# Moving a modulation projection from TensorE to ScalarE and GpSimd, and reordering the v products, in a two-layer linear-attention kernel

## What was changed

TensorE keeps only part 1 (four chunks) of layer one's film scale half. ScalarE scales the other chunks in place and GpSimd adds them up: four chunks in layer one, eight in layer two. The slot that part 0 of layer one's film held now takes layer two's Wv (before: its Wk) and is free when GpSimd has added. The copy of the film rows by VectorE becomes an addition in layer one and goes in layer two. In layer two GpSimd also adds the output bias to x. The v products of tiles 1 and 2 move around the turn of the k maxima. Warm-up matmuls go from 15 + 6 to 13 + 3 ahead of the first transposes. Layer one's q and output biases are loaded already spread, 256 KB each, instead of being spread by TensorE.

```diff
 RAW_PARTS = {("weights", 0, K): 0, ("weights", 0, V): 1, ("weights", 0, Q): 2, ("film", 0, 0): 3, ("film", 0, 1): 4,
-             ("film", 0, 2): 0, ("film", 0, 3): 1, ("weights", 1, K): 3, ("weights", 1, V): 4, ("weights", 0, O): 2,
+             ("film", 0, 2): 0, ("film", 0, 3): 1, ("weights", 1, K): 4, ("weights", 1, V): 3, ("weights", 0, O): 2,
...
+FILM_ON_ACT = (CHUNKS, EMB_CHUNKS)
+FILM_ON_PE = (1,)
-WARM_UP = (15, 6, 4)
+WARM_UP = (13, 3, 4)
...
-                    if kind_before == "film" and part_before < 2:
-                        sp.wait_ge(film_used, 2 * layer_before + part_before + 1)
+                    if (kind_before, part_before) == ("film", 0):
+                        sp.wait_ge(film_gathered, gathered(0))
+                    elif (kind_before, part_before) == ("film", 1):
+                        sp.wait_ge(film_used, len(FILM_ON_PE))
...
+                if RAW_ORDER[n] == ("film", 0, 2):
+                    sp.dma_start(bias_spread[:, 0, :], a["q_bias_0"]).then_inc(q_bias_loaded, 16)
+                    sp.dma_start(bias_spread[:, 1, :], a["out_bias_0"]).then_inc(out_bias_loaded, 16)
...
 # attention, TensorE
-                pe.wait_ge(k_exp_ready, nth(layer, TILES - 1))
-                pe.wait_ge(v_ready, nth(layer, TILES - 2))
+                pe.wait_ge(v_ready, nth(layer, 1))
...
+                    pe.wait_ge(k_exp_ready, nth(layer, t))
+                    if t >= TILES - 2:
                         pe.wait_ge(v_ready, nth(layer, t))
...
 # order of TensorE
-                    film_part(layer, 0)          # both layers
...
+                project_v(layer, 1)
+                if layer:
                     turn_k_max(layer)
-                project_v(layer, 1)
+                    project_v(layer, 2)
                 shift_k(layer)
                 if layer == 0:
-                    spread_bias(0)
                     film_part(layer, 1)
-                project_v(layer, 2)
-                if layer == 0:
-                    spread_bias(1)
+                    project_v(layer, 2)
                 project_v(layer, 3)
-                if layer:
-                    film_part(layer, 1)
                 attention(layer)
...
 # VectorE
-            def copy_film(layer):
-                dve.wait_ge(film_used, 2 * (layer + 1))
-                dve.tensor_copy(film_scale_rows[:, :], film_scale_psum.rearrange("p c n -> p (c n)"))\
-                   .then_inc(film_copied, 1)
+            def copy_film():
+                of_pe = film_scale_psum.rearrange("p c n -> p (c n)")
+                dve.wait_ge(film_used, len(FILM_ON_PE))
+                dve.wait_ge(film_gathered, gathered(0))
+                dve.tensor_tensor(film_scale_rows[:, :], film_scale_rows[:, :], of_pe, ALU.add).then_inc(film_copied, 1)
...
 # ScalarE
+            def weigh_film(layer, chunks):
+
+                for c in chunks:
+                    slot, loaded, count = raw_slot("film", layer, c // CHUNKS)
+                    chunk = slot[:, c % CHUNKS, :]
+                    if c % CHUNKS == 0:
+                        act.wait_ge(emb_cols_ready, 1)
+                        act.wait_ge(loaded, count)
+                    act.activation(chunk, chunk, ACT.Copy, scale=emb_cols[:, c, 0:1]).then_inc(film_scaled, 1)
...
                 mask_v(layer, 0)
+                weigh_film(layer, range(CHUNKS))
                 mask_v(layer, 1)
+                if layer:
+                    weigh_film(layer, range(CHUNKS, EMB_CHUNKS))
+                    mask_v(layer, 2)
...
 # GpSimd
+            def gather_film(layer):
+
+                for c in range(1, FILM_ON_ACT[layer]):
+                    done = gathered(layer) - (FILM_ON_ACT[layer] - 1) + c - 1
+                    first, second = (raw_slot("film", layer, n // CHUNKS)[0][:, n % CHUNKS, :] for n in (0, c))
+                    pool.wait_ge(film_scaled, sum(FILM_ON_ACT[:layer]) + c + 1)
...
+                    pool.tensor_tensor(film_scale_rows[:, :], first, second, ALU.add).then_inc(film_gathered, 1)
...
                     low_weights(layer, Q)
+                gather_film(layer)
                 if layer == 0:
                     low_weights(1, K)
                     low_weights(1, V)
                 if layer:
+                    for t in range(TILES):
+                        bias_residual(t)
                     pool.wait_ge(att_ready, layer + 1)
                     low_weights(layer, O)
```

More of the change, by code:

```diff
@@ L53 @@
 Y_STRIDE = 256
-WARM_UP = (15, 6, 4)
+WARM_UP = (13, 3, 4)
 EARLY, MIDDLE, LATE = 2, CHUNKS, 2 * CHUNKS
 BIASED = [(Q, 0), (O, 0), (Q, 1), (O, 1)]
-BIAS_LOW_ROW = P // 2
 BIAS_V_COLS = sum(CHUNKS * DIM // h for h in HEADS)
@@ L107, in build_program @@
         params = sb("params", [P, LAYERS, PARAMS])
-        bias_rows = q[:, 1, :]
-        bias_split = sb("bias_split", [P, DIM], F32R)
-        bias_selector = sb("bias_selector", [P, 2, P], F32R)
         bias_spread = sb("bias_spread", [P, 2, DIM])
@@ L156, in build_program @@
         k_turned_psum = psum_t[:, 1, :, :]
-        bias_spread_psum = psum_t[:, 1, :, :].rearrange("p c n -> p (c n)")
         idle = q[:, 0, 0:P]
@@ L199, in build_program @@
         bias_v_loaded = sem("bias_v_loaded")
-        bias_rows_zero, bias_rows_loaded = sem("bias_rows_zero"), sem("bias_rows_loaded")
         q_bias_loaded, out_bias_loaded = sem("q_bias_loaded"), sem("out_bias_loaded")
-        bias_split_step, bias_selector_ready = sem("bias_split_step"), sem("bias_selector_ready")
-        bias_spread_done, bias_copied = sem("bias_spread_done"), sem("bias_copied")
         q_seeded, res_biased = sem("q_seeded"), sem("res_biased")
@@ L212, in build_program @@
             sem("masks_step"), sem("mask_turned"), sem("mask_most_ready"), sem("mask_spread"), sem("mask_top_step"))
-        (emb_cols_zero, emb_cols_ready, film_used, film_weighted, film_copied, film_turned, film_summed, film_added,
-         film_step) = (
-            sem("emb_cols_zero"), sem("emb_cols_ready"), sem("film_used"), sem("film_weighted"), sem("film_copied"),
+        (emb_cols_zero, emb_cols_ready, film_used, film_scaled, film_gathered, film_weighted, film_copied, film_turned,
+         film_summed, film_added, film_step) = (
+            sem("emb_cols_zero"), sem("emb_cols_ready"), sem("film_used"), sem("film_scaled"), sem("film_gathered"),
+            sem("film_weighted"), sem("film_copied"),
             sem("film_turned"),
@@ L280, in gated_low, with gathered @@
             return (TILES - 1) * layer + t if t else layer + 1
+        def gathered(layer):
+            return sum(max(n - 1, 0) for n in FILM_ON_ACT[:layer + 1])
         def raw_slot(kind, layer, part):
@@ L342, in _ @@
                     sp.dma_start(bias_v[:, :], a["bias_v"]).then_inc(bias_v_loaded, 16)
-                    sp.wait_ge(bias_rows_zero, 1)
-                    for row in (0, BIAS_LOW_ROW):
-                        sp.dma_start(bias_rows[row:row + 2, :], a["bias_rows_0"]).then_inc(bias_rows_loaded, 16)
+                if RAW_ORDER[n] == ("film", 0, 2):
+                    sp.dma_start(bias_spread[:, 0, :], a["q_bias_0"]).then_inc(q_bias_loaded, 16)
+                    sp.dma_start(bias_spread[:, 1, :], a["out_bias_0"]).then_inc(out_bias_loaded, 16)
                 if RAW_ORDER[n] == ("weights", 1, Q):
@@ L419, in turn_q @@
                     pe.wait_ge(film_added, 2 * layer + 1)
-                elif layer == 0:
-                    pe.wait_ge(bias_copied, 2)
                 if t == TILES - 1:
@@ L491, in attention @@
                 width = DIM // HEADS[layer]
-                pe.wait_ge(k_exp_ready, nth(layer, TILES - 1))
-                pe.wait_ge(v_ready, nth(layer, TILES - 2))
+                pe.wait_ge(v_ready, nth(layer, 1))
                 pe.wait_ge(v_masks_ready, 2 * (layer + 1))
                 for t in range(TILES):
-                    if t == TILES - 1:
+                    pe.wait_ge(k_exp_ready, nth(layer, t))
+                    if t >= TILES - 2:
                         pe.wait_ge(v_ready, nth(layer, t))
@@ L520, in film_part @@
                 slot, loaded, count = raw_slot("film", layer, part)
-                if part == 0:
+                if part == FILM_ON_PE[0]:
                     pe.wait_ge(xT_scaled, CHUNKS * nth(layer, TILES - 1))
@@ L526, in film_part @@
                     mm = pe.matmul(film_scale_psum[c * QUAD:(c + 1) * QUAD].rearrange("p c n -> p (c n)"),
-                                   emb_cols[:, part * CHUNKS + c, :], slot[:, c, :], start=part == 0, stop=part == 1)
+                                   emb_cols[:, part * CHUNKS + c, :], slot[:, c, :],
+                                   start=part == FILM_ON_PE[0], stop=part == FILM_ON_PE[-1])
                 mm.then_inc(film_used, 1)
             def turn_film(layer):
-                pe.wait_ge(film_copied, layer + 1)
+                if layer:
+                    pe.wait_ge(film_gathered, gathered(1))
+                else:
```

(51 more changed lines are left out.)

## The program it belongs to

```python
def layer(x, emb, src_mask):                       # layer one: H = 16
    xn = _layernorm(x, norm_scale, norm_bias)
    q = xn @ Wq + bq; k = xn @ Wk + bk; v = xn @ Wv + bv
    k = jnp.where(mask, -jnp.inf, k); v = jnp.where(mask, 0.0, v)
    q = jax.nn.softmax(q, axis=-1)                 # over a head's width
    k = jax.nn.softmax(k, axis=2)                  # over the sequence
    attn = jnp.einsum('bhse,bhsd->bhed', k, v)
    y = jnp.einsum('bhtd,bhed->bhte', q, attn)
    emb_out = jax.nn.silu(emb) @ film_emb_W + film_emb_b      # 1024 -> 2 x 512
    scale, shift = jnp.split(emb_out, 2, axis=-1)
    h = _layernorm(y, film_norm_scale, film_norm_bias) * (1.0 + scale[:, None, :]) + shift[:, None, :]
    return x + jax.nn.silu(h) @ film_out_W + film_out_b
```

## Baseline

| what | value |
|---|---|
| time, median of 3 runs | 138.63 us (138.57 to 138.74) |
| the profiled execution | 138.65 us, span 136.9 us |
| PE, DVE, ACT, POOL busy | 94%, 72%, 58%, 52% of the span |
| chain that ended last | PE 78%, ACT 7%, DVE 6%, POOL 6% |
| first `normed` of VectorE | starts at 5.79 us, 0.55 us long |
| the two bias-spreading matmuls, L552, in the chain | 0.22 us each |
| load of layer two's Wv issued | at 34.27 us |
| one chunk on ACT (L971), on POOL (L1156) | about 0.62 us, about 1.3 us |

### Its profile

One profiled execution on the slowest core, in us unless ns is written; L12 is line 12 of the kernel. 1 busy time (PEld: TensorE's weight loads), 2 busy tenths in 40 slices (PEclk: granted clock), 3 DMA queues, 4 the chain that ended last, 5 costly groups with the idle time before them and its releaser, 6 DMA issues.

```text
span 136.9 us, 2386 instructions; the slowest of 8 cores (135.4 to 136.9 us)
## 1 busy us (share of the span) xinstructions
PE 128.4 (94%) x867; PEld 105.8 (77%) x867; DVE 98.3 (72%) x204; ACT 79.8 (58%) x160; POOL 70.5 (52%) x98
## 2 busy tenths in 40 slices
PE   6997999999999999878999999999999999798992
PEld 6994777865888899765787888778778899576791
DVE  0449875569997877899879855479946867899531
ACT  4139279925569577546764779608490542744920
POOL 7647386979307999861656314910006932014530
PEclk9999999999999999999999999999999999999999
DMA  4899999769653979508991000016000000000323
GB/s 99 241 284 301 308 320 354 302 220 318 182 220 120 249 289 219 204 0 263 280 316 65 0 0 0 0 41 271 0 0 7 0 0 0 0 0 0 118 87 106
DMA packets 5059, 19.79 MB, mean 145 GB/s; under 512 B 1076, under 2 KB 1460, under 8 KB 3128
## 3 DMA queue, kind: packets, MB, share of 16 engines
q1 hardware_dynamic: 5048, 19.64, 45.3%
HBM read 18.59 MB, written 1.05 MB: 144 GB/s over the span
## 4 chain that ended last, share of the span: by engine, by line
PE 78%; ACT 7%; DVE 6%; POOL 6%; issue 1%
PE psum_w L386 40%; PE psum_k L386 13%; PE psum_t L393 7%; PE psum_k L558 6%; ACT turned L1039 3%; PE psum_k L514 3%; PE psum_t L526 3%; PE psum_k L501 2%; POOL w_low_k L1156 2%; POOL turned_low L1150 2%; ACT turned L983 2%; POOL x_rstd L1136 1%; ACT turned_high L1045 1%; PE psum_k L457 1%; DVE normed L639 1%
## 5 line engine op out<-in xcount | busy, mean ns | idle before, releaser
L983 ACT ACTIVATE turned<-psum_t,params 128x128 f32<-128x128 f32 x32 | 12.1, 460 | 10.9 <-PE psum_t L393 7.7
L1156 POOL TENSOR_TENSOR w_low_o<-raw_weights,w_high_o 128x512 fp32r<-128x512 f32 x8 | 10.4, 1326 | 14.2 <-DVE att L770 14.2
L1039 ACT ACTIVATE turned<-psum_t,film_shift,film_scale 128x128 f32<-128x128 f32 x32 | 12.1, 458 | 7.8 <-PE psum_t L393 7.8
L1156 POOL TENSOR_TENSOR w_low_q<-raw_weights,w_high_q 128x512 fp32r<-128x512 f32 x8 | 11.5, 1465 | 5.8 <-ACT w_high_q L971 5.0
L1156 POOL TENSOR_TENSOR w_low_k<-raw_weights,w_high_k 128x512 fp32r<-128x512 f32 x7 | 9.7, 1412 | 9.2 <-ACT w_high_k L971 6.2
L791 DVE SCALAR_TENSOR_TENSOR film_shift_rows<-raw_weights,emb_cols,film_shift_rows 128x512 f32<-128x512 f32 x14 | 14.1, 1008 | 0.5
L996 ACT ACTIVATE v<-psum_w,v_mask 128x512 f32<-128x512 f32 x8 | 5.5, 692 | 13.2 <-PE psum_w L386 13.2
L1028 ACT ACTIVATE q<-q 128x512 f32<-128x512 f32 x8 | 5.1, 633 | 12.9 <-DVE q L746 12.9
L1141 POOL TENSOR_TENSOR y_rstd<-y_var,minus_half 128x1 f32<-128x1 f32 x8 | 4.5, 559 | 15.1 <-DVE y_var L835 15.1
L1156 POOL TENSOR_TENSOR w_low_v<-raw_weights,w_high_v 128x512 fp32r<-128x512 f32 x8 | 10.5, 1333 | 1.2 <-ACT w_high_v L971 1.1
L386 PE MATMUL psum_k<-w_high_k,turned_high 128*128 128x512 f32 x32 | 10.2, 406 | 0.4 <-DVE w_high_k L660 0.3
(11 more groups left out here) (137 smaller groups left out, 326.2 us busy)
## 6 DMA issues: line engine op xcount, KB each, us to landing
raw_weights<-in_L_cond_film_emb_W SPq DMA_DIRECT2D x4, 1024.0 KB, 13.5
raw_weights<-in_L_cond_W_emb SPq DMA_DIRECT2D x4, 1024.0 KB, 9.3
raw_weights<-in_L_cond_Wv SPq DMA_DIRECT2D x2, 1024.0 KB, 7.2
raw_weights<-in_L_cond_Wq SPq DMA_DIRECT2D x2, 1024.0 KB, 11.3
x_rows<-in_x SPq DMA_DIRECT2D x4, 256.0 KB, 5.7
raw_weights<-in_L_cond_Wk SPq DMA_DIRECT2D x4, 256.0 KB, 5.2
raw_weights<-in_L_cond_Wk SPq DMA_DIRECT2D x1, 1024.0 KB, 6.9
raw_weights<-in_L_cond_film_out_W SPq DMA_DIRECT2D x1, 1024.0 KB, 7.5
```

Of the source, the lines that this page charges most:

```text
L983: act.activation(turned[:, t, c, :], first_xT(c) if first else psum_t[:, turn_bank(t), c, :], ACT.Identity, scale=params[:, layer, LN_SCAL ...
L1039: act.activation(turned[:, t, c, :], psum_t[:, turn_bank(t), c, :], ACT.Silu, scale=film_scale[:, layer, c:c + 1], bias=film_shift[:, laye ...
L1156: pool.tensor_tensor(w_low[m][:, c, :], slot[:, c, :], w_high[m][:, c, :], ALU.subtract)\
```

## Timing with the edit

The edit cost 7.1% of the run time.

The kernel after the change takes 148.73 us (median of 4 runs, 148.1 to 153.74), the one before 138.60 us beside it (138.54 to 138.74). The ratio is 1.0711, with a 95% interval of 1.0687 to 1.0735. The profiled execution took 148.19 us, with a span of 146.4 us on its slowest core, against 136.9 before. The later runs were on two other chips, where most cores had a lower granted clock than here (0.96 to 0.99 against 1.0 for the kernel before). That kernel took 141.62 us on the second chip and 142.38 us on the third; the kernel after ran again on the third alone, in 148.18 us. So experiments are compared with runs on their own chip.

What follows compares the result with a forecast made beforehand. TensorE was taken to bound the kernel where the change acts. Layer one was to end 1.2 us later and layer two to give 2.0 us back, -0.8 us in all: 137.8 us, range 135.6 to 139.3.

Steps and rivals of the forecast that it cites:

- TensorE bounds, so what it loses counts in full unless another engine is waited for.: On the last-ending chain, 19 to 54 and 74 to 115 us: work taken from TensorE counts in full, unless another engine binds.
- Fewer warm-up matmuls at the start give 1.5 us.: At the start: 16 warm-ups instead of 21 end about 1.8 us earlier; VectorE passes on some 1.5 us.
- Layer two keeps its 2.0 us, since GpSimd's sums end long before they are needed.: Layer two: film parts of 1.00 and 0.99 us go; GpSimd's added work ends near 104 us, so 2.0 us are kept.
- Wv, whose slot the sums now hold, comes late and delays the first exponential of q in layer one.: Layer one: Wv issued about 38.2 us, there at 45.1; exponential done at 47.9 instead of 45.95, TensorE waits some 3 us.
- VectorE would be ready by then.: Layer one, not stated in the prediction: it had only ScalarE's cast of Wv ahead of q's first exponential, done at 47.9.
- The strongest way to a slower kernel, 139.3 us, was longer sums and a longer load.: Sums of 1.6 us each beside a busy VectorE and Wv landing in 7.5 us cost 1.5 us more; slower had chance 0.20.

## Review

### Why the prediction was wrong

The main cause: the film sums given to GpSimd read SBUF while VectorE works there too, and the two engines held each other up; and in layer one VectorE's queue now waits for the last of these sums. So the first q of each layer came late. TensorE lost its place as the one limit: it waited 6.1 us in layer one and 1.4 + 2.1 us in layer two, and went on at half clock. With the film halves back on TensorE, the loads of Wk and Wv back in their old order and all else of the change kept, the kernel took 0.9941 times the time of the one before, so the film move carries the whole loss: on one chip 5.1 us for layer one's part and 2.3 us for layer two's. In layer two the cause is the reading itself, since fills that only write took it away. In layer one it is mostly the order: VectorE's addition of the film rows waits for the last sum, and the four bias additions behind it then run beside GpSimd's low parts of Wk, in 6.12 us instead of 2.49.

The two traces give the sum, in spans: TensorE reached its wait in layer one 1.8 us early (0.3 of it from the start, the rest the film part and the two spreading matmuls that it no longer has) and then waited 6.1 us, so that the first q was turned 4.3 us later than before; about 1.6 us more until the first k product of layer two; in layer two 2.0 us of film matmuls gone against 1.4 us of waiting for the diagonals; 2.1 us of waiting for the first q; and 2.1 us more to the end. Together 9.5 us, from 136.9 to 146.4.

Point by point:

- *TensorE bounds, so what it loses counts in full unless another engine is waited for.* The condition held the answer. TensorE's film work did go, but VectorE's queue took over, on the slowest core with a late load close behind.
- *Fewer warm-up matmuls at the start give 1.5 us.* They gave 0.3 on the slowest core. The first transposes came 1.25 us earlier (7.37 instead of 8.62 us), but the order of VectorE puts the second tile of x ahead of the first casts, and that tile came at 8.33 us instead of 6.99. I took its arrival as fixed; why it was late is not shown. On the other seven cores that tile came earlier, and the median core gained 0.8 us (VectorE's maximum over the mask started at 21.9 us instead of 22.7).
- *Layer two keeps its 2.0 us, since GpSimd's sums end long before they are needed.* This is the step that failed worst. The sums did end early, at 105.65 us, 6.6 us before TensorE turned the film rows. What they did to VectorE had been put at nothing. Five weighted additions took 8.40 us instead of 3.97, two steps of the k shift 1.12 and 1.71 us instead of 0.16 and 0.69, and a scaling with one tensor as input 1.50 us instead of 0.48. With the sums replaced by fills of at least the same length, which read nothing, all of them were as short as before. The Trainium skill, "SBUF — State Buffer", section "Who interferes with whom", says that an instruction of VectorE with two SBUF inputs contends with one of GpSimd that reads SBUF, not with one that only writes. The traces agree: 0.79 us for one addition alone (3.97 / 5), 1.68 beside a sum (8.40 / 5). They also show that the wait does not shrink with the instruction: four additions of just four columns took 2.26 us beside GpSimd's low parts of Wk against 0.37 where GpSimd was idle.
- *Wv, whose slot the sums now hold, comes late and delays the first exponential of q in layer one.* It came late, by more than forecast on the slowest core: the load was issued at 40.02 us (forecast 38.2), was there at 46.86 (forecast 45.1), and its cast ended at 49.04; with the exponential behind it that is 49.7 where I had 47.9. (The forecast's own terms give an issue at 37.9 us and a wait of 4 us for TensorE, not 38.2 and 3; this moves the forecast by 0.3 us at most.) But on none of the eight cores was this what the exponential waited for.
- *VectorE would be ready by then.* Not written down, and wrong: its addition of the film rows waits for the last sum, and the four bias additions behind it then met GpSimd's low parts of Wk and took 6.12 us instead of 2.49. So on the slowest core the exponential came at 50.45 to 51.08 us, and on every core it waited for VectorE's q, for 1.4 to 4.2 us after Wv had been cast. Narrowing these additions to four columns gave only 0.8 us, as on the slowest core Wv then held ScalarE until 49.8 us; a core with an early Wv ended in that run at 140.7 us, against 145.5 on the slowest. With Wv loaded early as well, and fills for sums, the first q was turned at 45.5 us on the slowest core.
- *The strongest way to a slower kernel, 139.3 us, was longer sums and a longer load.* It priced the sums' own 1.6 us beside a busy VectorE and overlooked that VectorE pays too. The trace of the kernel before had both: beside GpSimd's low parts of Wq, in layer one, VectorE's five weighted additions took 6.66 us, and in layer two, with GpSimd idle, 3.97.
- *The clock was left out.* After 6.1 us of idle time TensorE's granted clock was 0.50, which is 1.2 of 2.4 GHz, from 51 to 54 us, and 0.50 again behind the waits of layer two. A q product with the turn ahead of it took 4.84 and 5.03 us there instead of 3.03. In layer one the clock fell on all eight cores. In layer two it fell on four; the others, behind the same waits, kept it and took 1.3 us less from there to the end. Idle matmuls in TensorE's waits held it at 1.00 in layer two on every core, and the kernel took 1.35 us less. In layer one they were too few to fill the wait on most cores, and the clock fell there; on the two cores where they left under 1 us of it, the stretch behind took 1.2 us less than on the slowest.

### What to carry to other kernels

Before work moves to GpSimd, list what VectorE does in SBUF at that time, the instructions with two inputs first: both engines' work can be longer, and the price is to be read at VectorE's next result that someone waits for. When an in-place sum or copy gates a buffer's release or heads an in-order queue, follow every instruction behind it, not only the one that uses the result. If two engines are late by nearly the same amount, the time of an experiment that relieves one shows little; relieve both, and look at every core, as the two need not be late in the same order on all.

### What had not been expected of the hardware

An instruction of VectorE of four columns can be held for most of its neighbour's time on GpSimd: it took 1.12 us instead of 0.16, beside sums of 1.48 us. In layer one a wait of about 6 us halved TensorE's granted clock on all eight cores. In layer two waits of 1.4 and 2.1 us, with work between them, did so on four cores of eight in the same execution and not on the others; what decides between them is not shown. On two other chips the kernel before, with TensorE 94% busy where it was profiled, ran at a granted clock of 0.96 to 0.99 on most cores. It took 3.0 us longer than on the first chip on one of them and, by the median, 3.8 us longer on the other; why the clock is lower there was not tried.
